# A depthwise convolution as 64x64 quadrant products on TensorE, over two blocks of rows

## What was changed

`u` becomes [64 rows, 576 channels, 2 blocks, 130]: block b holds image rows 64b to 64b+63, each with a zero at either end. The first stage stores it in pieces of 130 words, five DMAs for each half step in place of two, in the image's order of rows and no longer reversed. The second stage takes all 576 channels on TensorE: 8 channels lie on partitions 0 to 63 and 8 on 64 to 127, and a matmul is one channel and column shift, a 64x64 band against 256 columns (both row blocks). Four such products stand next to each other in program order, two halves of rows by two of columns, and the row halves go to different banks. A band matrix knows nothing of the neighbour block, so rows 63 and 64 of the image come from GpSimd, by way of DRAM. ScalarE and VectorE share the copies out of PSUM; ScalarE squares a whole group at once, VectorE sums it. The diff, cut:

```diff
+GC = 16
+PER = CPG // GC
+NQK = 2 * HEADS * PER
+NG = C3 // GC
...
-        ut = st.sb("ut", [M, NU, NM, T])
-        ul = st.sb("ul", [REST, NU, T])
+        ut = st.sb("ut", [M, NU, NM, TR, W + 2])
+        ul = st.sb("ul", [REST, NU, TR, W + 2])
...
-                back = HW - (e * HW // 2 + (n - OWN) * T) - T
-                sp.dma_start(u[0:NM * M, back:back + T].rearrange("(m p) t -> p m t", p=M), ut[:, i % NU]).then_inc(stored[i % NU], 16)
-                sp.dma_start(u[NM * M:C3, back:back + T], ul[:, i % NU]).then_inc(stored[i % NU], 16)
+                rows = slice(TR * (n - OWN), TR * (n - OWN + 1))
+                for m in range(NM):
+                    sp.dma_start(u[rows, M * m:M * m + M, e, :].rearrange("r p w -> p r w"), ut[:, i % NU, m]).then_inc(stored[i % NU], 16)
+                sp.dma_start(u[rows, NM * M:C3, e, :].rearrange("r p w -> p r w"), ul[:, i % NU]).then_inc(stored[i % NU], 16)
...
+            for edge in (0, W + 1):
+                nc.gpsimd.memset(ut[:, :, :, :, edge:edge + 1], 0.0)
+                last = nc.gpsimd.memset(ul[:, :, :, edge:edge + 1], 0.0)
+            last.then_inc(edged, 1)
...
-            return by_row(ul[:, i % NU] if m == NM else ut[:, i % NU, m])[:, ::-1, :]
+            return (ul[:, i % NU] if m == NM else ut[:, i % NU, m])[:, :, 1:W + 1]
...
+def first_channel(n):
+    if n >= NQK:
+        return 2 * C + (n - NQK) * GC
+    triple, part = divmod(n, PER)
+    return triple % 2 * C + triple // 2 * CPG + part * GC
+def depthwise_and_scores(nc, u, dww, turned_w, band_mask, temperature, d, attn_d):
+    NTR, NI, NT, NPAIR = 3, 3, 3, 3
+    GK = GC // 2
+    TW = band_mask.shape[1]
+    NU = 2
+    VT = 4
+    SQUARE_LAG, REDUCE_LAG = 4, 5
+    GRAMS, NORMS, SCORES = ({2 * PER * (hd + 1) + lag: hd for hd in range(HEADS)} for lag in (1, 5, 6))
...
+        it = st.sb("it", [128, NI, GK, 2, W + 2])
+        tt = st.sb("tt", [128, NT, 3 * GK, TW])
+        tw = st.sb("tw", [128, NG * GK * 3, 3])
...
-                dve.wait_ge(product, NBK * (n - NT + 1))
-            m0 = 3 * (first_channel(n) if n < NQK else 2 * C + (n - NQK) * GC)
+                dve.wait_ge(product, NU * (n - NT + 1))
+            m0 = 3 * GK * n
             nc.vector.tensor_tensor(
                 tt[:, n % NT, :, :].rearrange("p m (y i) -> p m y i", i=3),
-                mask[:, :].rearrange("p (a y i) -> p a y i", a=1, i=3).to_broadcast([128, GW, TW // 3, 3]),
-                tw[:, m0:m0 + GW, :].rearrange("p m (a i) -> p m a i", a=1).to_broadcast([128, GW, TW // 3, 3]),
+                mask[:, :].rearrange("p (a y i) -> p a y i", a=1, i=3).to_broadcast([128, 3 * GK, TW // 3, 3]),
+                tw[:, m0:m0 + 3 * GK, :].rearrange("p m (a i) -> p m a i", a=1).to_broadcast([128, 3 * GK, TW // 3, 3]),
...
+        def quarter(n, part, j, b):
+            rows = group_rows(n)[64 * b:64 * b + 64].rearrange("p (i q s j) w -> p i q s j w", i=2, q=NU, s=2)
+            bank = po[(NU * n + part) % NPAIR][64 * j:64 * j + 64].rearrange("p i (s b w) -> p i s b w", s=2, b=2)
+            return rows[:, :, part, :, j], bank[:, :, :, b]
+        def whole(n, part):
+            rows = vt[:, n % 2].rearrange("p (i q s) f -> p i q (s f)", i=2, q=NU)
+            return rows[:, :, part], po[(NU * n + part) % NPAIR][:, :, :]
+        def ring_free(engine, triple):
+            if triple >= NTR:
+                engine.wait_ge(stored[triple % NTR], 32 * PER * (triple // NTR))
+                engine.wait_ge(gram, (triple - NTR) // 2 + 1)
+                engine.wait_ge(squared, PER * (triple - NTR + 1))
+        def staging_free(engine, n):
+            k = n - NQK
+            if k >= 2:
+                engine.wait_ge(v_stored[n % 2], 64 * (k // 2))
...
+            def load(n):
+                for i in range(2):
+                    c0 = first_channel(n) + GK * i
+                    sp.dma_start(it[64 * i:64 * i + 64, n % NI].rearrange("p c b w -> p (c b w)"),
+                                 u[:, c0:c0 + GK].rearrange("r c b w -> r (c b w)")).then_inc(loaded[n % NI], 16)
+            early = 2 * 3 * GK
+            sp.dma_start(mask[:, :], band_mask).then_inc(masked, 16)
+            sp.dma_start(tw[:, 0:early, :].rearrange("p m i -> p (m i)"), turned_w[:, 0:3 * early]).then_inc(first_taps, 16)
+            load(0)
+            load(1)
+            sp.dma_start(tw[:, early:, :].rearrange("p m i -> p (m i)"), turned_w[:, 3 * early:]).then_inc(taps_loaded, 16)
+            load(2)
...
+                if n + NI < NG:
+                    sp.wait_ge(product, NU * (n + 1))
+                    load(n + NI)
+                if n >= NQK:
+                    sp.wait_ge(act_out, act_units(NU * n + 1))
+                    sp.wait_ge(dve_out, dve_units(NU * n + 1))
+                    rows = vt[:, n % 2].rearrange("p c (b w) -> p c b w", b=2)
+                    c0 = first_channel(n)
+                    for j in range(2):
+                        for b in range(2):
+                            r = 64 * j + b
+                            sp.dma_start(img_rows[65 * b:65 * b + 63, c0 + j:c0 + GC:2, :], rows[r:r + 63, :, b, :]).then_inc(v_stored[n % 2], 16)
+                elif n % PER == PER - 1:
+                    triple = n // PER
+                    sp.wait_ge(act_out, act_units(NU * n + 1))
+                    sp.wait_ge(dve_out, dve_units(NU * n + 1))
+                    c0 = first_channel(PER * triple)
+                    for tile in range(c0 // 128, (c0 + CPG - 1) // 128 + 1):
+                        sp.wait_ge(seam_stored[tile], 16)
+                    sp.dma_start(ot[63:65, triple % NTR, :, 0:W], img_rows[63:65, c0:c0 + CPG, :]).then_inc(fixed, 16)
...
+            pool.wait_ge(seam_loaded, 128)
+            pool.wait_ge(seam_taps, 32)
+            for tile in range(VT + 1):
+                part = slice(0, 128 if tile < VT else 64)
+                for tap in range(9):
+                    dy, dx = divmod(tap, 3)
+                    done = 9 * tile + tap
+                    x, w = sx[part, tile, dy:dy + 2, dx:dx + W], sw[part, tile, tap:tap + 1]
+                    if tap:
+                        if done > 1:
+                            pool.wait_ge(tapped, done)
+                        nc.gpsimd.tensor_scalar(sm[part], x, w, None, ALU.mult).then_inc(weighed, 1)
+                        pool.wait_ge(weighed, 8 * tile + tap)
+                        nc.gpsimd.tensor_tensor(so[part, tile], so[part, tile], sm[part], ALU.add).then_inc(tapped, 1)
+                    else:
+                        nc.gpsimd.tensor_scalar(so[part, tile], x, w, None, ALU.mult).then_inc(tapped, 1)
+                pool.wait_ge(tapped, 9 * (tile + 1))
+                pool.dma_start(img[128 * tile:min(128 * tile + 128, C3), 63 * W:65 * W],
+                               so[part, tile].rearrange("p r w -> p (r w)")).then_inc(seam_stored[tile], 16)
...
             def convolve(n):
-                pe.wait_ge(loaded[n % 2], 32 * (n // 2 + 1))
+                pe.wait_ge(loaded[n % NI], 32 * (n // NI + 1))
                 pe.wait_ge(built, n + 1)
-                for k in range(NBK * n, NBK * (n + 1)):
-                    wait(pe, copied, k - NBANK + 1)
-                    for c in range(PB):
-                        at = k % NBK * PB + c
+                for part in range(NU):
+                    k = NU * n + part
+                    if k >= NPAIR:
+                        pe.wait_ge(act_out, act_units(k - NPAIR))
+                        pe.wait_ge(dve_out, dve_units(k - NPAIR))
+                    for s in range(2):
                         for dx in range(3):
-                            last = mm(po[k % NBANK][:, c * W:(c + 1) * W], tt[:, n % NT, 3 * at + dx, 0:H], it[:, n % 2, at, dx:dx + W],
-                                      start=dx == 0, stop=dx == 2, skip_group_check=True)
+                            for i in range(2):
+                                rows = slice(64 * i, 64 * i + 64)
+                                for j in range(2):
+                                    at = 4 * part + 2 * s + j
+                                    last = mm(po[k % NPAIR][64 * j:64 * j + 64, i, 2 * W * s:2 * W * (s + 1)].rearrange("p (b w) -> p b w", b=2),
+                                              tt[rows, n % NT, 3 * at + dx, 0:64], it[rows, n % NI, at, :, dx:dx + W],
+                                              start=dx == 0, stop=dx == 2, skip_group_check=True)
                     last.then_inc(product, 1)
...
-                pe.wait_ge(copied, NBK * 2 * PER * (hd + 1))
+                pe.wait_ge(fixed, 16 * (2 * hd + 2))
                 wait(pe, scored, hd)
                 for w in range(W):
                     p = 64 * (w % 2)
                     last = mm(pg[p:p + CPG, :], q[:, :, w], k[:, :, w], start=w < 2, stop=w >= W - 2, skip_group_check=True)
                 last.then_inc(gram, 1)
-                pe.wait_ge(squared, 2 * PER * (hd + 1))
+            def norms(hd):
```

(198 more changed lines are left out.)

20 lines of the change are left out of this document (3 added, 17 removed).

## The program it belongs to

```python
b, c, h, w = x.shape                              # x is normalised by group before
qkv = jnp.einsum('bchw,oc->bohw', x, qkv_w[:, :, 0, 0, 0])      # 192 -> 576 channels
qkv = _conv3d(qkv[:, :, None], qkv_dw_w, groups=3 * c, pad=1)[:, :, 0]  # 3x3 per channel
...
q, k, v = jnp.split(qkv, 3, axis=1)
q = _l2norm(q.reshape(b, heads, cpg, hw))
k = _l2norm(k.reshape(b, heads, cpg, hw))
...
attn = jnp.einsum('bhcn,bhdn->bhcd', q, k) * temperature       # 48x48 for each of 4 heads
```

## The kernel as it stood

| what | us |
|---|---|
| time, median of 3 runs | 1869.1 (1862.84 to 1945.49) |
| span of the profiled execution, slowest core (its own time) | 1859.4 |
| spans of the 8 cores | 1842.8 to 1859.4 |
| PE busy / DVE busy / ACT busy over the span | 1419.3 / 1450.3 / 854.1 |
| first and last issue of a store of `u` in the first stage (16 steps, 32 half steps) | 264.8, 488.5 |
| first issue of a `dw_it` load; first and last convolution matmul; first instruction of the third stage | 494.1; 513.3, 896.1; 905.3 |
| ACT in the second stage: 112 copies of 128x512 from PSUM | 62.9 busy, 592 ns each |
| ACT in the second stage: squares, 384 and their 384 accumulator reads | 112.8 and 71.9 busy |
| PE waits in the second stage: for the band matrices, for input | 25.1 (once), 18.2 (4 times) |

### Profiler output for the unedited kernel

How to read it: one execution, slowest core, us unless ns; L and a number is a source line. 1 busy time by engine, 2 the same in 40 slices (tenths; PEclk the granted TensorE clock), 3 DMA queues, 4 the chain that set the end, 5 groups by cost and what they waited for, 6 DMA issues and landing times. The chain is left out here.

```text
span 1859.4 us, 24651 instructions; the slowest of 8 cores (1842.8 to 1859.4 us)
## 1 busy us (share of the span) xinstructions
PE 1419.3 (76%) x9196; PEld 1003.0 (54%) x9196; DVE 1450.3 (78%) x1616; ACT 854.1 (46%) x1845; POOL 342.8 (18%) x274
## 2 busy tenths in 40 slices
PE   0799989999598999998657786787395777606777
PEld 0455557777398999998633342222173555402333
DVE  5889955555289798998599992666787899979995
ACT  1587854454145465652345541000122466746663
POOL 1466721111000000000133220000253321010000
PEclk9999979999898999999678887978697766757889
DMA  9566625555678786877799987999432343252552
GB/s 294 184 204 221 215 68 179 186 185 175 194 174 220 182 220 176 233 196 189 177 213 264 252 215 190 273 295 294 141 114 80 119 147 125 102 203 83 185 190 68
DMA packets 254095, 345.08 MB, mean 186 GB/s; under 512 B 16788, under 2 KB 181849, under 8 KB 253845
## 3 DMA queue, kind: packets, MB, share of 16 engines
q1 hardware_dynamic: 153465, 245.38, 44.7%
q10 hardware_dynamic: 88320, 55.59, 10.3%
q0 software_dynamic: 12192, 42.54, 8.4%
HBM read 216.96 MB, written 126.49 MB: 185 GB/s over the span
## 5 line engine op out<-in xcount | busy, mean ns | idle before, releaser
L731 PE MATMUL dw_p<-dw_it,dw_tt 128*128 128x128 f32 x2688 | 313.8, 281 | 43.3 <-DVE dw_tt L630 25.1
L731 PEld LDWEIGHTS dw_p<-dw_it,dw_tt 128*128 128x128 f32 x2688 | 312.1, 198 | 45.5 <-issue 26.2
L232 POOL TENSOR_TENSOR np_xs<-np_xt,np_xs 128x1024 fp32r<-128x1024 f32 x64 | 167.7, 2627 | 281.6 <-ACT np_xs L354 173.3
L630 DVE TENSOR_TENSOR dw_tt<-dw_mask,dw_tw 128x6192 f32<-128x6192 f32 x28 | 184.7, 6600 | 23.6 <-DMA dw_tw<-in_turned_w 18.5
L1013 PE MATMUL bc_p<-bc_z,bc_wc 128*32 128x256 f32 x2304 | 141.1, 409 | 56.7 <-DVE bc_z L1072 48.0
L845 DVE SCALAR_TENSOR_TENSOR dw_vo<-dw_vi,dw_wv,dw_vo 128x1024 f32<-128x1024 f32 x128 | 163.2, 1283 | 3.2
L1208 PE MATMUL ap_p<-ap_vt,ap_pw 96*96 96x512 f32 x256 | 137.5, 700 | 34.1 <-DMA ap_xt<-in_x 34.1
L1072 DVE STREAM_TRANSPOSE bc_z<-bc_xp 128x1536 f32<-128x1536 f32 x56 | 157.6, 2914 | 7.7 <-DMA bc_xp<-d 7.7
L1013 PEld LDWEIGHTS bc_p<-bc_z,bc_wc 128*32 128x32 f32 x2304 | 77.7, 117 | 120.1 <-DVE bc_z L1072 50.9
L913 POOL DMA_DIRECT2D bc_xp<-d x80 | 43.6, 553 | 535.2 <-POOLq L51 407.6
L405 DVE BATCH_NORM_STATS2 np_bn<-np_xt 128x6 f32<-128x512 f32 x192 | 119.8, 678 | 24.8 <-DMA np_xt<-in_x_tiles 24.6
(11 more groups left out here) (402 smaller groups left out, 3091.9 us busy)
## 6 DMA issues: line engine op xcount, KB each, us to landing
np_xt<-in_x_tiles SPq DMA_DIRECT2D x64, 768.0 KB, 4.9
u<-np_ut SPq DMA_DIRECT2D x32, 1024.0 KB, 4.3
d<-dw_ot ACTq DMA_DIRECT2D x28, 1024.0 KB, 9.5
dw_it<-u SPq DMA_DIRECT2D x54, 512.0 KB, 7.3
bc_xp<-d SPq DMA_DIRECT2D x100, 144.0 KB, 6.8
bc_xp<-d POOLq DMA_DIRECT2D x48, 288.0 KB, 7.1
t<-bc_xt ACTq DMA_DIRECT2D x16, 768.0 KB, 7.3
ap_vt<-d SPq DMA_DIRECT2D x16, 768.0 KB, 21.9
```

Of the source, the lines that this page charges most:

```text
L232: nc.gpsimd.tensor_tensor(xs[:, n % NS, 1, 0:3:2, :], tile_of(n)[:, 0:3:2, :], plain(xs[:, n % NS, 0, 0:3:2, :]), ALU.subtract).then_inc(l ...
L630: nc.vector.tensor_tensor(tt[:, n % NT, :, :].rearrange("p m (y i) -> p m y i", i=3), mask[:, :].rearrange("p (a y i) -> p a y i", a=1, i= ...
L731: last = mm(po[k % NBANK][:, c * W:(c + 1) * W], tt[:, n % NT, 3 * at + dx, 0:H], it[:, n % 2, at, dx:dx + W], start=dx == 0, stop=dx == 2 ...
```

## A guess before measuring

The prediction took TensorE to bound the second stage and summed 1869 - 102 (TensorE) - 12 (start) + 20 (v groups) + 10 (waits) + 5 (first stage) = 1790 us; it forecast 1788 us, between 1745 and 1850.

## On the chip

Run time went up by 10.3%.

The changed kernel takes 2054.5 us (median; 2050.7 to 2059.7), the kernel before 1866.3 us: a ratio of 1.103, 95% interval 1.100 to 1.106. It is 188 us slower. The profiled execution has a span of 2053.7 us. Some executions of a kernel find one die or both at a lower granted clock and take some per cent longer, as the 1945.5 us in the table of before, and the ratios and the times of the experiments leave these out.

What follows compares the result with a forecast made beforehand.

Steps and rivals of the forecast that it cites:

- the term of 5 us for the first stage: First stage: writing 520 B pieces in place of 2 KB, its store landing within a half step, was allowed 5 us.
- late stores could hold up that stage: First stage: late stores holding it up could add to either the main or the slower case; no size given.
- TensorE bounds the second stage: Second stage: convolution matmuls 313.8 us and gram products 48.6 us of about 411 us; VectorE stays just below TensorE.
- its convolution matmuls would take 212 us: Second stage: 3456 records, if four 64x64 quadrants overlap as column tiles do; 261 us with the gram products.
- the rival, in which only two do: Second stage: two quadrants at once, 117 ns per record, convolution 404 us, kernel near 1930 us; any slower outcome got 0.07.
- 102 were forecast: Second stage: TensorE's convolution and gram products together were to take 261 us, 102 us less than before.
- 130 us of DMA engines for the stores of the stage: Second stage: 512 B store packets, 25.5% of the DMA engines' stage for 28 groups, come to about 130 us for 36.
- Loads get cheap: Second stage: loads become cheap for the DMA engines; said beside the price of the stores, with no size.
- priced at 10 us: Finer waits for copies and seam rows were to add 10 us.
- 20 were allowed: Second stage, twelve v groups: 1 MB in and out in 6 us with two staging buffers and later stores, 20 us allowed.
- 10 to 15 us at the start: Start of the kernel: the first build shrinks, which was to take 10 to 15 us away.

## Looking back

### Why the prediction was wrong

I forecast 1788 us, faster; it was 2054, slower.

**The main cause: stores to DRAM whose pieces don't start and end on 64 B.** The first stage wrote each image row as 130 words, 520 B, one right behind the other, so that most starts are no multiple of 64 B. The prediction counted this as smaller pieces only and allowed 5 us. The first stage grew by 195 us. With pieces of 512 B left 520 B apart the kernel took 2011.8 us and the stores 382 us; with the same pieces 512 B apart it took 1849.7 us and the stores 226 us, 2 more than before the change. The cost of one piece fell from 88 to 32 ns of a DMA engine by its address alone. In parts: the starts made 163 of the 195 us, the 8 B over 512 about 29, and the fourfold number of pieces, which is what the 5 us were meant for, 2. This is the step that failed: the term of 5 us for the first stage. The prediction's sentence that late stores could hold up that stage named the place, but neither the reason nor a price.

The Trainium skill, "DMA: Bandwidth & Descriptors", section "How a descriptor splits into AXI transactions", says that a descriptor which doesn't start on 256 B spends extra beats on its first transaction. Its table counts 25 beats for 18 in one such case. The direction agrees, but the size doesn't: 88 ns against 32 is 2.8 times as much, while 576 B pieces at multiples of 64 B, most of which are none of 256 B, cost 33 ns, hardly more than 32, and reads of pieces 520 B apart cost nothing that shows (386.4 us for the second stage against 386.0). What costs here is a write off the 64 B grid (a finer grid wasn't tried). Why it costs so much stays open: the profile counts the same bytes read and written with the fast starts and with the slow ones.

**"TensorE bounds the second stage": wrong as well, and hidden behind the first.** That its convolution matmuls would take 212 us was nearly right (221.6): four 64x64 quadrants do overlap, at 64 ns per record of 256 columns, so the rival, in which only two do, did not come. (Its price was wrong too: 404 us for the convolution in place of 212 makes 1982 us by the prediction's own terms, not 1930.) The Trainium skill, "TensorE: Matmul & The Clock Gate", "Part 3: Packing small matmuls — row/col tiling", says that small matmuls at different tile positions of the array, by rows, by columns or both, run at the same time; by the 64 ns this trace agrees, for both kinds together. But the 92 us taken from TensorE's work (102 were forecast) were not on the path: the stage's length in the mean of the cores went from 401.6 to 398.5 us. Two runs with aligned pieces show what was. Multiplying only one of the three column shifts took 108 us of matmul time away and shortened the stage by 11 us; loading only half of the channels of most groups took 22% of the bytes away and shortened it by 45 us. The rate points the same way. The stage moved 80.9 MB at 197 GB/s before and 79.8 MB at 201 after; with all of its transfers it stayed between 201 and 210 GB/s in every run, in pieces of 512 B, 8.3 KB or 9.2 KB. So the transfers are the main bound, though not the only one: at 203 GB/s the 17 MB left out were worth 85 us, and 45 came. The prediction worked out 130 us of DMA engines for the stores of the stage, but never added the loads to them.

**"Loads get cheap": the step that hid this.** Long contiguous pieces of 8.3 KB replaced 512 B ones. They do cost the DMA engines less: SP's queue, with the loads and the stores of v, took 205 us of all 16 engines for 52.1 MB (51.6% of 398 us), and 242 us for 51.9 MB (61.5% of 393 us) where the same loads were cut into 512 B pieces. But the stage was not shorter for it: 398.5 us with the long pieces, 386.0 with the short ones. With the long pieces ScalarE stood longer at its issues before the squares (132.4 us against 98.2), and TensorE waited longer for ScalarE's copies of q and k (66.6 us against 47.9); whether the one makes the other wasn't tested.

**The allowances.** Waits of TensorE for the copies of q/k groups were priced at 10 us and came to 67 on ScalarE alone; ScalarE was held 12.5 us at the issue of two stores, and up to 13.1 at a single one. With those stores on SP's queue (and pieces of 576 B) the kernel went only from 1879.2 to 1872.4 us, but TensorE then waited 57 us for loads and 44.5 us for the two rows that SP fetches behind the stores, so the price of ScalarE's hold alone isn't known. The last twelve groups, with two staging buffers, cost 25 us of waiting, where 20 were allowed. Of the 10 to 15 us at the start 8 came: the first matmul starts 11.0 us after the first load, where it was 19.2.

### What to carry to other kernels

Before an inner dimension in DRAM is padded, work out the address of every piece written, not only its length: keep starts and ends at multiples of 64 B, or leave the padding out of DRAM and zero it once in SBUF. Before work is moved off an engine, multiply the stage's bytes by its measured rate: with 80 MB in 400 us at about 200 GB/s, this stage had little to win from TensorE. A wait that ends at one engine's copies can be full DMA engines seen from there. Moving the issue to another queue tests that only if nothing else stands behind it in the new queue; taking bytes away tests it more directly. A run that takes an engine's work away can lower its granted clock, as it did for TensorE here (0.86 to 0.64): count the busy time that went, not the instructions.

### What the runs showed of the hardware

- A write to DRAM of 512 B costs a DMA engine 32 ns with starts 512 B apart and 88 ns with starts 520 B apart; 576 B at multiples of 64 B cost 33 ns; 2 KB pieces in the kernel before cost 89 ns (51.8% of 16 engines over 228 us, 21127 packets). A piece of 512 B off the grid costs as much as one of four times its size on it.
- Reads of 512 B pieces 520 B apart are no slower than of pieces 512 B apart (386.4 and 386.0 us for the second stage).
- Four 64x64 quadrants at 256 columns of float32 need 64 ns per record (granted clock 0.86 in that stage), against 117 ns for a 128x128 record of 128 columns (0.93).
- Two DMA issues of 1008 pieces each held ScalarE for 12.5 us when the DMA engines were busy; the shortest single issue of the same line took 0.27 us and the longest 13.1.
- With loads and stores of all 8 cores running, the second stage moved 201 to 210 GB/s per profiled core with loads in 512 B, 8.3 KB or 9.2 KB pieces.
- With a third of its convolution matmuls TensorE's granted clock in the stage fell from 0.86 to 0.64, and its mean record went from 419 to 561 ns.
